# The order of loads and roundings in a gated MLP with per-sequence adapters: beside W_down, and at the start

### Which function is being tuned?

```python
# layer 0: W_gate, W_up (1376 x 512), W_down (512 x 1376), adapters of rank 16, one of 16 a sequence
def lora_add(base, inp, A, B):
    t = einsum('bri,bni->bnr', A[0][idx0], inp)
    return base + einsum('bor,bnr->bno', B[0][idx0], t) * 0.5
gate = lora_add(einsum('bnh,fh->bnf', x, W_gate), x, A_gate, B_gate)
up   = lora_add(einsum('bnh,fh->bnf', x, W_up),   x, A_up,   B_up)
act  = silu(gate) * up
x = x + lora_add(einsum('bnf,hf->bnh', act, W_down), act, A_down, B_down)
# layer 1: W (512 x 512), adapters of rank 32, one of 5 a sequence
low = einsum('bsi,bir->bsr', x, lora_A[idx1])
x = x + einsum('bsi,oi->bso', x, W) + einsum('bsr,or->bso', low, lora_B_w) * 0.5
```

### What was edited?

It reorders three places.

- Beside W_down: SyncE issues W_down's blocks without the loads of `b_down`, `a_one` and `b_one` in front of the fifth; `b_down` is loaded behind block 5, `a_one` and `b_one` behind block 8. ScalarE and VectorE round `b_down` behind block 6 and no longer ahead of block 2.
- At the start: the first weights come in two pieces and no longer four, each row block of x in one load (the first two came in two each), and the indices are loaded behind the second row block and wrapped behind its rounding. The first two blocks of B come in 8 loads and no longer 16.
- VectorE's first work (with ScalarE's order to match): the difference T2 is made ahead of the first B's `lo`, T1's and T2's roundings and the next block's `front` move forward, T3's moves back, the first `lo_of_late` moves ahead of the first `c11`, and `lo` of act block 2 comes ahead of the second `lo_of_late`.

```diff
 # SyncE, start
+            def load_first_b():
+                for b in range(SEQS):
+                    sp.dma_start(b_raw[b % 2:STACK:2, :, b // 2 * 2 * P:(b // 2 + 1) * 2 * P],
+                                 b_gate_up[bass.ds(seq[b], 1), 0, :, :, :].rearrange("i p c n -> (i p) c n")).then_inc(first_b_loaded, 16)
...
-            for k in range(HC):
-                sp.dma_start(w_raw[:, 0, k * piece:(k + 1) * piece], ...).then_inc(w0_loaded[k], 16)
-                for tok in x_pieces[k]:
-                    sp.dma_start(x_full[:, k, tok], x_t[k * P:(k + 1) * P, tok]).then_inc(x_loaded[i], 16)
-                    if i == 0:
-                        sp.dma_start(idx_raw..., sequence_indices).then_inc(idx_loaded, 16)
-                    i += 1
+            load_first_w(0)          # columns 0 to 256 of 1024
+            load_x(0)
+            load_first_w(1)          # the rest
+            load_x(1)
+            sp.dma_start(idx_raw..., sequence_indices).then_inc(idx_loaded, 16)
+            load_x(2)
+            load_x(3)
...
-            load_b(0, 0)
-            load_b(0, 1)
+            load_first_b()
 # SyncE, W_down
-            for i in (2, 3):
+            for i in range(2, FC - 1):
                 sp.wait_ge(down_lo_ready, i - 1)
                 load_down(order[i], i % 2)
-            sp.wait_ge(a_down_lo_ready, 2)
-            (8 loads of b_down; wait for b_ready FC and b_down_ready; 8 loads of a_one, 1 of b_one)
-            for i in range(HC, FC - 1):
-                sp.wait_ge(down_lo_ready, i - 1)
-                load_down(order[i], i % 2)
-                if i == LATE:
+                if i == 5:
+                    (wait for a_down_lo_ready 2 and b_ready FC; 8 loads of b_down)
+                if i == 6:
                     (load_one 0 and 1; wait for act_lo_ready FC; 4 loads of x)
+                if i == 8:
+                    (wait for b_down_ready; 8 loads of a_one, 1 of b_one)
 # ScalarE, start and W_down
             hi_of_b(0)
             hi_of_b(1)
-            hi_of_mix(0, T1)
+            hi_of_mix(1, T1)
+            hi_of_mix(3, T2)
             hi_of_t(0, t_stacks[0], t_full)
-            hi_of_mix(1, T3)
+            hi_of_mix(2, T3)
             activate(0, first_act, first_banks(0)[0])
             activate(1, silu_short, first_banks(1)[0][0:SHORT])
-            hi_of_mix(2, T2)
+            hi_of_front(16, 1)
             hi_of_t(1, t_stacks[1], t_full)
-            hi_of_mix(3, T4)
-            hi_of_front(16, 1)
+            hi_of_mix(4, T4)
...
-            act.wait_ge(b_down_loaded, 16 * SEQS)
-            nc.scalar.copy(down_short_hi[SHORT:P], b_down_raw).then_inc(b_down_hi_ready, 1)
             for i in range(2, FC - 1):
                 act.wait_ge(down_step_done, i - 1)
                 hi_of_down(i, 16 * (i // 2 + 1), i % 2)
                 if i + LATE < FC:
                     hi_of_late_act(i + LATE)
+                if i == LATE:
+                    act.wait_ge(b_down_loaded, 16 * SEQS)
+                    nc.scalar.copy(down_short_hi[SHORT:P], b_down_raw).then_inc(b_down_hi_ready, 1)
 # VectorE, start
-                if k == 0:
+                if k == 1:
                     wrap_indices()
...
             mix(T3, mix_full(T2), mix_full(T3))
+            mix(T2, mix_full(T2), mix_full(T1), after=1)
             lo_of_b(0)
...
             t_of_short(0, lambda: lo_of_b(1))
-            mix(T2, mix_full(T2), mix_full(T1), after=1)
             mix(T4, mix_full(T4), mix_full(T2), after=3)
-            t_of_short(1, lambda: lo_of_mix(0, T1))
+            lo_of_mix(0, T1)
+            t_of_short(1, lambda: lo_of_front(1, 1))
             lo_of_mix(1, T2)
-            lo_of_front(1, 1)
...
             sums_of(0, 1)
+            lo_of_mix(2, T3)
...
+            lo_of_late(0, 1)
             c11(1, FIRST_W, 1)
-            lo_of_late(0, 1)
-            lo_of_mix(2, T3)
             lo_of_front(2, 0)
...
                 c11(n + 1, f + 1, 1 - s)
+                if f == FIRST_W:
+                    lo_of_act(2, up_banks(0))
                 lo_of_late(n, 1 - s)
                 c12(n, f, s)
-                if f == FIRST_W:
-                    lo_of_act(2, up_banks(0))
```

More of the change, by code:

```diff
@@ L31 @@
 LORA_SCALE = 0.5
-X_PIECES = HC + 2
-PIECES = HC
+X_PIECES = HC + 1
+PIECES = 2
 PAIRS = (FC - 1) // 2
@@ L155, in gated_lora_mlp_then_lora_linear @@
         t_one = b_raw[0:GROUP, 0, :]
-        x_loaded = [sem(f"x_loaded{i}") for i in range(X_PIECES)]
-        w0_loaded = [sem(f"w0_loaded{k}") for k in range(HC)]
+        x_loaded = [sem(f"x_loaded{i}") for i in range(HC)]
+        w0_loaded = [sem(f"w0_loaded{k}") for k in range(PIECES)]
         w_loaded = [sem(f"w_loaded{s}") for s in range(2)]
@@ L169, in gated_lora_mlp_then_lora_linear @@
         a_one_loaded = sem("a_one_loaded")
+        first_b_loaded = sem("first_b_loaded")
         b_loaded = [sem(f"b_loaded{s}") for s in range(2)]
@@ L253, in gated_lora_mlp_then_lora_linear @@
         engines = ctx.enter_context(nc.Block())
-        x_pieces = [[slice(0, HALF), slice(HALF, TOK)]] * 2 + [[slice(0, TOK)]] * (HC - 2)
+        w0_pieces = [slice(0, 2 * P), slice(2 * P, 2 * H)]
+        x_pieces = [[slice(0, HALF), slice(HALF, TOK)]] + [[slice(0, TOK)]] * (HC - 1)
         out_pieces = [(o, slice(n * HALF, (n + 1) * HALF)) for o in range(HC) for n in range(HALVES)]
@@ L315, in load_one, with load_x, load_first_w @@
                 sp.dma_start(one_raw[k], w_one[k * P:(k + 1) * P, :]).then_inc(one_loaded[k], 16)
-            piece = 2 * H // PIECES
-            i = 0
-            for k in range(HC):
-                sp.dma_start(w_raw[:, 0, k * piece:(k + 1) * piece],
-                             w_gate_up[0, :, k * piece:(k + 1) * piece]).then_inc(w0_loaded[k], 16)
-                for tok in x_pieces[k]:
-                    sp.dma_start(x_full[:, k, tok], x_t[k * P:(k + 1) * P, tok]).then_inc(x_loaded[i], 16)
-                    if i == 0:
-                        sp.dma_start(idx_raw[:, :, :].rearrange("p t b -> p (t b)"), sequence_indices).then_inc(idx_loaded, 16)
-                    i += 1
+            def load_x(k):
+                sp.dma_start(x_full[:, k, :], x_t[k * P:(k + 1) * P, :]).then_inc(x_loaded[k], 16)
+            def load_first_w(i):
+                sp.dma_start(w_raw[:, 0, w0_pieces[i]], w_gate_up[0, :, w0_pieces[i]]).then_inc(w0_loaded[i], 16)
+            load_first_w(0)
+            load_x(0)
+            load_first_w(1)
+            load_x(1)
+            sp.dma_start(idx_raw[:, :, :].rearrange("p t b -> p (t b)"), sequence_indices).then_inc(idx_loaded, 16)
+            load_x(2)
+            load_x(3)
             sp.dma_start(w_raw[:, 1, :], w_gate_up[1, :, :]).then_inc(short_loaded, 16)
@@ L367, in _ @@
                              a_down[bass.ds(seq[b], 1), :, :].rearrange("i p n -> (i p) n")).then_inc(a_down_loaded, 16)
-            for i in (2, 3):
+            for i in range(2, FC - 1):
                 sp.wait_ge(down_lo_ready, i - 1)
                 load_down(order[i], i % 2)
-            sp.wait_ge(a_down_lo_ready, 2)
[L372 to L381, removed]
-            for i in range(HC, FC - 1):
-                sp.wait_ge(down_lo_ready, i - 1)
-                load_down(order[i], i % 2)
-                if i == LATE:
+                if i == 5:
+                    sp.wait_ge(a_down_lo_ready, 2)
+                    sp.wait_ge(b_ready, FC)
+                    for b in range(SEQS):
+                        sp.dma_start(b_down_raw[b % 2:GROUP:2, b // 2, :],
+                                     b_down[bass.ds(seq[b], 1), :, :].rearrange("i p n -> (i p) n")).then_inc(b_down_loaded, 16)
+                if i == 6:
                     for k in range(2):
@@ L390, in _ @@
                         sp.dma_start(x_full[:, k, :], x_t[k * P:(k + 1) * P, :]).then_inc(x_again[k], 16)
+                if i == 8:
+                    label = indices(1, LABELERS)
+                    sp.wait_ge(b_down_ready, 1)
+                    for b in range(SEQS):
+                        sp.dma_start(a_one_raw[:, b * P:(b + 1) * P],
+                                     a_one[bass.ds(label[b], 1), :, :].rearrange("i p n -> (i p) n")).then_inc(a_one_loaded, 16)
+                    sp.dma_start(b_one_raw, b_one).then_inc(b_one_loaded, 16)
             sp.wait_ge(down_lo_ready, FC - 2)
@@ L463, in _ @@
         def _(act):
-            piece = 2 * H // PIECES
             def hi_of_b(f):
                 slot = f % 2
-                act.wait_ge(b_loaded[slot], 16 * SEQS * (f // 2 + 1))
+                if f < 2:
+                    act.wait_ge(first_b_loaded, 16 * SEQS)
+                else:
+                    act.wait_ge(b_loaded[slot], 16 * SEQS * (f // 2))
                 nc.scalar.copy(b_stack[:, slot, :], b_raw[0:STACK, slot, :]).then_inc(b_hi_ready, 1)
@@ L475, in hi_of_t, with hi_of_mix @@
                 nc.scalar.copy(stack[2 * GROUP:STACK, :], t).then_inc(t_again_ready, 1)
```

(31 more changed lines are left out.)

### What does the profiler show before the change?

One profiled execution on the slowest core, in us unless ns is written; L12 is line 12 of the kernel. 1 busy time (PEld: TensorE's weight loads), 2 busy tenths in 40 slices (PEclk: granted clock), 3 DMA queues, 4 the chain that ended last, 5 costly groups with the idle time before them and its releaser, 6 DMA issues.

```text
span 247.5 us, 3271 instructions
## 1 busy us (share of the span) xinstructions
PE 228.9 (92%) x1105; PEld 190.4 (77%) x1105; DVE 157.8 (64%) x228; ACT 108.3 (44%) x165; POOL 2.6 (1%) x6
## 2 busy tenths in 40 slices
PE   7699899989999999999999904999999999999995
PEld 3589888867788888888788703788888898888885
DVE  2687799899797898989886509031125994040264
ACT  5673696656355666647555225121114431020130
POOL 1000000000000000000000000000000200000000
PEclk9989999999999999999999995799999999999999
DMA  4972551134323414132034011566211100000017
GB/s 156 362 210 62 149 149 26 32 72 142 118 55 110 131 33 118 45 103 77 12 82 120 11 32 52 152 238 272 83 47 42 42 0 3 0 0 0 3 53 286
DMA packets 16432, 22.77 MB, mean 92 GB/s; under 512 B 2722, under 2 KB 10818, under 8 KB 16418
## 3 DMA queue, kind: packets, MB, share of 16 engines
q1 hardware_dynamic: 16418, 22.59, 29.6%
HBM read 20.48 MB, written 2.10 MB: 91 GB/s over the span
## 4 chain that ended last, share of the span: by engine, by line
PE 73%; DVE 9%; SPq 7%; DMA 4%; ACT 3%; issue 3%; DVEq 0%
PE psum L949 31%; PE psum L1000 26%; PE psum L1168 4%; SPq L305 4%; PE psum L1013 3%; DMA full<-x_t 2%; PE psum L1189 2%; PE psum L1237 2%; DVE parts L665 2%; DVE w_lo L665 2%; SPq L373 2%; PE psum L959 2%; PE psum L968 1%; DVE full L734 1%; DVE t_both L665 1%
## 5 line engine op out<-in xcount | busy, mean ns | idle before, releaser
L1000 PE MATMUL psum<-parts,w_hi 128*128 128x512 f32 x224 | 70.1, 394 | 1.7 <-DVE w_lo L665 0.9
L949 PE MATMUL psum<-parts,w_hi 128*128 128x512 f32 x176 | 48.4, 397 | 1.9 <-DVE parts L665 1.9
L1000 PEld LDWEIGHTS psum<-parts,w_hi 128*128 128x128 f32 x224 | 39.9, 189 | 9.2 <-issue 1.5
L1000 PE MATMUL psum<-parts,w_lo 128*128 128x512 f32 x112 | 43.6, 389 | 0.0
L665 DVE TENSOR_TENSOR w_lo<-w_raw,w_hi 128x256 fp32r<-128x256 f32 (+4 forms) x45 | 22.0, 509 | 31.8 <-ACT w_hi L603 26.5
L949 PEld LDWEIGHTS psum<-parts,w_hi 128*128 128x128 f32 x176 | 33.6, 193 | 9.2 <-ACT w_hi L528 2.3
L949 PE MATMUL psum<-early_act,w_hi 128*128 128x512 f32 x88 | 25.9, 420 | 9.4 <-DVE w_lo L665 9.4
L949 PEld LDWEIGHTS psum<-early_act,w_hi 128*128 128x128 f32 x88 | 17.6, 206 | 13.6 <-DVE w_lo L665 9.8
L949 PE MATMUL psum<-parts,w_lo 128*128 128x512 f32 x88 | 27.7, 397 | 0.0
L1000 PEld LDWEIGHTS psum<-parts,w_lo 128*128 128x128 f32 x112 | 21.0, 188 | 4.7
L665 DVE TENSOR_TENSOR parts<-full,parts 128x1024 fp32r<-128x1024 f32 (+1 forms) x18 | 19.8, 1103 | 5.6 <-ACT parts L531 3.0
(11 more groups left out here) (105 smaller groups left out, 284.6 us busy)
## 6 DMA issues: line engine op xcount, KB each, us to landing
w_raw<-w_gate_up SPq DMA_DIRECT2D x10, 512.0 KB, 3.5
b_raw<-b_gate_up SPq DMA_DIRECT2D x88, 48.0 KB, 2.1
full<-x_t SPq DMA_DIRECT2D x6, 512.0 KB, 6.2
w_raw<-w_down SPq DMA_DIRECT2D x11, 256.0 KB, 2.8
out_t<-full SPq DMA_DIRECT2D x7, 256.0 KB, 2.3
full<-x_t SPq DMA_DIRECT2D x4, 256.0 KB, 4.0
w_raw<-w_one SPq DMA_DIRECT2D x4, 256.0 KB, 2.9
w_raw<-w_gate_up SPq DMA_DIRECT2D x4, 128.0 KB, 4.7
```

What stands on the lines that cost most here:

```text
L949: mm = nc.tensor.matmul(out[:, n, :], w, v[:, n, :], start=first and w is w_h and v is v_h, stop=False)
L1000: mm = nc.tensor.matmul(out, w, v[k], start=first and k == 0 and w is w_h and v is v_hi, stop=closes and k == 1 and w is w_l, skip_group_c ...
```

### How fast was the old version?

| what | before |
|---|---|
| device time, median of 3 runs (range) | 250.89 us (248.87 to 251.12) |
| profiled execution: its own time | 249.46 us |
| profiled execution: span of the records | 247.5 us |
| busy: TensorE (PE), VectorE (DVE), ScalarE (ACT) | 228.9, 157.8, 108.3 us |
| share of the chain that ended last: PE, DVE, SyncE's queue (SPq), DMA, ACT | 73%, 9%, 7%, 4%, 3% |

### Faster or slower?

Change in run time: -6.1%.

| what | before | after |
|---|---|---|
| device time, median of 4 runs (range) | 251.0 us (248.87 to 251.68) | 234.84 us (234.6 to 237.23) |
| ratio of the times, 95% interval | | 0.939 (0.931 to 0.947) |
| profiled execution: its own time, span | 249.46, 247.5 us | 234.77, 233.0 us |
| busy: PE, DVE, ACT | 228.9, 157.8, 108.3 us | 225.8, 157.1, 108.0 us |

Medians are of all executions; ratios leave out those that lie over 1.5% above the fastest of their kernel.

The account below looks back on a forecast made before the run. TensorE was taken to set the end almost everywhere, except at the gap beside W_down. From 250.9 us, minus 12.5 us there and plus 0.8 us at the start gave 239.2 us, range 236.0 to 242.8 us (8 times in 10).

Parts of the forecast that it names:

- the one for the order beside W_down: Beside W_down: TensorE's 9.38 us gap goes and the clock does not fall (3.16 us): minus 12.5 us.
- the one for the start: At the start: later A against half as many B loads and VectorE's new order, a small loss, net plus 0.8 us.
- A would come about 3 us later: At the start: indices wrapped behind the second row of x delay the adapters' A by about 3 us.
- the products with A might start late: At the start: TensorE's products with A may start late because A comes about 3 us later; no separate size.
- The gain of eight loads of B in place of sixteen: At the start: half as many B loads, ahead of the 1.21 us wait at 31.17 us, offset the loss; no separate size.
- The forecast rival: Beside W_down: b_down's issues and x's reload hold a later block, gap returns, start loses 2 us: about 253 us; no separate chance.

### Why was the prediction wrong in its range, and where?

The prediction was 239.2 us, from 236.0 to 242.8 us, with 0.95 for faster by over 1%. The direction held; the time, 234.84 us, lies 1.2 us under the range. Of its two terms, the one for the order beside W_down held, and the one for the start had the wrong sign.

**The main cause of the outcome, forecast as minus 12.5 us.** ScalarE and VectorE work through fixed lists, and the rounding of `b_down` (the B of the adapter for W_down) stood ahead of W_down's third block, although TensorE waits for it only behind the last of W_down's ten steps of full blocks. ScalarE waited 8.83 us for its load, and everything behind it waited too; TensorE stood still for 9.38 us, and its next eighteen products took 7.24 us in place of 4.08 us because the granted clock had fallen. That is 12.5 us in the trace of before. In four other traces with the same gap the eighteen products took 5.78 to 6.39 us, so the clock's share was at its largest in the trace that the forecast used. With this part of the change alone the kernel took 237.37 us against 250.43 us, 13.1 us less, and the stretch from about 65 us to the end, 179.3 to 180.9 us in the profiles of five kernels with the old place, took 168.3 us in each of three without it: 11.0 to 12.6 us. The remainder of the 13.1 us is not traced. With `b_down`'s loads issued where they had stood and only its rounding late, TensorE had no wait beside W_down either: the rounding's place did it. The Trainium skill's "PSUM — Partial Sum Buffer", section "Engine vs sequencer instructions", calls the queues of ScalarE and VectorE strict FIFO; the trace agrees: W_down's third block, whose load SyncE had issued by 131.1 us, was rounded at 148.64 us, straight behind `b_down`, for which ScalarE had waited 8.83 us.

**The step that failed: the net of plus 0.8 us for the start,** a small loss that the forecast made of later loads of the adapters' A against fewer loads of B and VectorE's new order. The start gained: with the old order beside W_down put back the rest of the change took 246.93 us against 250.43 us, 3.5 us less. Its parts:

- The forecast was that A would come about 3 us later, since the indices are wrapped later, and that the products with A might start late. The first half was right: SyncE issued A at 11.28 us and not at 8.12 us. The second was not: these products began at 18.76 us, against 19.73 us before. The cost came by another path, B's issue, which stands behind A's on SyncE. With all new loads at the start and nothing else, B's issue ended at 23.1 us, TensorE waited 1.80 us at 31 us and the kernel took 249.15 us; with the eight B loads alone it ended at 21.1 us, TensorE did not wait there, and the kernel took 246.46 us. So whole rows and later indices together cost 2.7 us beside the eight B loads. They were not taken apart, and the whole change without them was not run.
- The gain of eight loads of B in place of sixteen was mis-sized. The sum set it against a wait of TensorE of 1.21 us at 31 us, in the trace of one execution of the kernel before; there ScalarE rounds `t_both`, an operand of the products with B, only after B has come. With nothing but the eight loads the kernel took 246.46 us against 251.06 us, 4.6 us less, and the wait was gone. In three other profiles with the old loads that wait was 2.96, 3.03 and 3.35 us (the last with VectorE's new order), and in two of them the clock fell behind it. The trace of before was not typical: its own time was 249.46 us, the median of before 251.0 us. Its wait at 31 us was short in part because TensorE came to it later: behind a wait of 1.91 us at 9.85 us and with a granted clock of 0.66 from 10 to 15 us, the products with A began at 19.73 us, against 18.54 to 19.10 us in the three others.
- VectorE's new order, with ScalarE's to match, took away two waits of TensorE of 0.9 and 0.8 us at 53 and 62 us, but alone it gave nothing (250.45 against 250.43 us): it puts another rounding of 1.0 us ahead of `t_both` on ScalarE, and the wait at 31 us was 3.35 us. With the new loads it pays: loads and order together are 3.5 us under before, the loads alone 1.9 us.

The sum of the two parts alone, 13.1 and 3.5 us, is 16.6 us, close to the 16.2 us of the whole change: they don't help or hinder each other by more than the runs can tell.

**The other side.** The forecast rival was that `b_down`'s eight issues and x's reload would hold back a later W_down block and bring the gap back. In the trace after they do stand between W_down's loads, and no wait of TensorE beside W_down is left: its steps leave ScalarE idle for up to 5.18 us at a time. Even with `b_down`'s loads issued where they had stood, which made ScalarE wait 5.09 us for W_down's fifth block, TensorE did not wait.

### What carries over to other kernels?

In engines that work through fixed lists, order the work by when its result is needed, and let nothing that waits for a late load stand ahead of work whose data are there: here one rounding, in the wrong place, cost 11.0 to 12.6 of some 250 us by the profiles, 1.7 to 3.2 us of it through the clock. Count the issues on the queue that loads; merging sixteen small loads into eight gave 4.6 us, where the wait in one trace had shown 1.2 us. A term that rests on a short wait near the start needs more than one execution: compare the profiled execution's own time with the median before summing from its rows.

### What did the runs show of the hardware?

- **A wait of 1.2 to 3.4 us may or may not cost the clock.** Behind waits of TensorE of 1.80, 2.53, 2.96 and 3.35 us at 31 us the granted clock fell (0.62 to 0.83 in the stretch from 30 to 35 us); behind 1.21, 1.99 and 3.03 us it stayed at 1.00. Nearer the start, a wait of 1.91 us at 9.85 us was followed by 0.66 from 10 to 15 us, and one of 1.68 us at 10.30 us by 1.00. The length of the wait alone did not decide it. The price is seen in twelve equal products behind the wait, in the timeline of the W_down part alone (granted clock 0.50 from 33.4 to 36.1 us) and of after (1.00):

```profile
32.30 1.26 PE L969 MATMUL psum<-t_both,b_stacks 96*128 96x256 f32 x8 [2.96 <-ACT t_both L474]
33.36 2.77 PE L990 MATMUL psum<-parts,early_act 128*128 128x256 f32 x12
```

```profile
30.98 1.18 PE L980 MATMUL psum<-t_both,b_stacks 96*128 96x256 f32 x8 [1.99 <-ACT t_both L486]
32.00 1.60 PE L1001 MATMUL psum<-parts,early_act 128*128 128x256 f32 x12
```

- **The same gap cost differently in five traces.** Behind the gap of 9.4 to 9.5 us the first eighteen products took 7.24 us in the profile of before, and 5.78, 5.78, 5.96 and 6.39 us in those of four other kernels with the same order beside W_down, against 4.08 us at full clock: 1.7 to 3.2 us for the clock. The Trainium skill's "TensorE: Matmul & The Clock Gate", section "What's actually happening", says that how many matmuls run at the low clock at a kernel's start varies between runs of one kernel. These five traces show such a spread behind a gap, from kernel to kernel; no run here shows it for one kernel.
- **An issue of a load whose address comes from a register took SyncE 0.5 to 0.8 us here, and not in step with its size**: sixteen loads of B of 48 KB took 11.86 us in before, eight of 96 KB 6.42 us in after (5.97 us with the eight loads alone), and eight loads of A of 64 KB 3.97 us in both. Per load that is 0.74, 0.80 (0.75) and 0.50 us.
